# Nine weight casts in four parts of the GpSimd load queue in place of three

**Profile.** How to read it: one execution, slowest core, us unless ns; L and a number is a source line. 1 busy time by engine, 2 the same in 40 slices (tenths; PEclk the granted TensorE clock), 3 DMA queues, 4 the chain that set the end, 5 groups by cost and what they waited for, 6 DMA issues and landing times.

```text
span 1173.5 us, 19594 instructions; the slowest of 8 cores (1144.5 to 1173.5 us)
## 1 busy us (share of the span) xinstructions
PE 1048.7 (89%) x7106; PEld 585.8 (50%) x7106; DVE 434.3 (37%) x731; ACT 281.0 (24%) x487; POOL 233.5 (20%) x328
## 2 busy tenths in 40 slices
PE   5899998997999949989889969999999987987995
PEld 2344443432344413535568846655567666753442
DVE  0343434444668838301642111212212211122567
ACT  0110132342223315323721101111011111112234
POOL 7000320203001010062122222111112222226000
PEclk9999999998999979989999989999999999897998
DMA  9999999999999999779999999999999999998937
GB/s 143 170 178 164 154 181 128 141 122 145 152 173 140 152 165 174 112 187 178 169 167 180 166 195 157 180 192 204 219 210 221 198 214 221 212 215 266 168 98 190
DMA packets 99286, 205.29 MB, mean 175 GB/s; under 512 B 7601, under 2 KB 12465, under 8 KB 99186
## 3 DMA queue, kind: packets, MB, share of 16 engines
q0 software_dynamic: 78400, 165.70, 87.2%
q1 hardware_dynamic: 20786, 38.25, 11.7%
HBM read 310.61 MB, written 46.40 MB: 304 GB/s over the span
## 4 chain that ended last, share of the span: by engine, by line
PE 65%; DMA 25%; issue 3%; DVE 3%; another core or an unknown queue 2%; ACT 1%; POOL 1%; ACTq 0%; DVEq 0%; POOLq 0%; SPq 0%
PE bk L147 63%; DMA rC<-wts 11%; DMA rA<-x 4%; DMA ms<-x 3%; DMA rS<-wts 2%; DMA rE<-wts 2%; DMA rD<-wts 2%; PE bk L823 1%; DVE rA L155 1%; PE bk L751 1%; DVE ms L155 0%; DVE rA L1416 0%; ACT ms L151 0%; ACT rC L151 0%
## 5 line engine op out<-in xcount | busy, mean ns | idle before, releaser
L151 ACT ACTIVATE rC<-bk,sml 128x192 bf16<-128x192 f32 (+3 forms) x160 | 76.8, 481 | 379.9 <-PE bk L147 376.9
L147 PE MATMUL bk<-rC 128*128 128x512 bf16 (+5 forms) x928 | 154.1, 323 | 12.0 <-DMA rC<-wts 10.3
L147 PE MATMUL bk<-rD,rB 128*128 128x128 bf16 x2048 | 121.7, 221 | 11.7 <-DMA rD<-wts 9.3
L147 PEld LDWEIGHTS bk<-rD,rB 128*128 128x128 bf16 x2048 | 118.2, 99 | 17.9 <-issue 16.5
L147 PEld LDWEIGHTS bk<-rC 128*128 128x128 bf16 (+1 forms) x928 | 86.7, 99 | 73.4 <-issue 23.5
L155 DVE TENSOR_TENSOR rA<-rA,bk 128x512 f32<-128x512 f32 x64 | 43.7, 684 | 177.9 <-PE bk L147 177.9
L147 PE MATMUL bk<-rE,rC 128*128 128x512 bf16 (+1 forms) x424 | 97.2, 384 | 5.2 <-issue 1.7
L147 PE MATMUL bk<-rC,rE 128*128 128x192 bf16 (+3 forms) x608 | 84.1, 297 | 4.5 <-DMA rE<-wts 4.5
L147 PE MATMUL bk<-rD,rA 128*128 128x512 bf16 x256 | 61.4, 391 | 19.8 <-DMA rA<-x 19.8
L147 PEld LDWEIGHTS bk<-rC,rE 128*128 128x128 bf16 x608 | 56.7, 99 | 28.7 <-issue 6.0
L147 PEld LDWEIGHTS bk<-rE,rC 128*128 128x128 bf16 (+1 forms) x424 | 41.6, 100 | 56.7 <-issue 13.0
(11 more groups left out here) (153 smaller groups left out, 1262.9 us busy)
## 6 DMA issues: line engine op xcount, KB each, us to landing
rE<-wts POOLq DMA_DIRECT2D x62, 512.0 KB, 22.0
rC<-wts POOLq DMA_DIRECT2D x58, 512.0 KB, 23.4
wb<-wts POOLq DMA_DIRECT2D x36, 512.0 KB, 85.2
rD<-wts POOLq DMA_DIRECT2D x32, 512.0 KB, 23.0
rS<-wts POOLq DMA_DIRECT2D x30, 512.0 KB, 61.1
rA<-x POOLq DMA_DIRECT2D x16, 512.0 KB, 47.9
yd<-ms SPq DMA_DIRECT2D x16, 512.0 KB, 9.4
out<-rA SPq DMA_DIRECT2D x32, 256.0 KB, 3.9
```

Source lines behind the costliest of these rows:

```text
L147: return e.matmul(o, lt, r, start=a, stop=z, skip_group_check=skip)
L151: return e.activation(o, i, f, **kw)
```

**Timings so far.**

| what | value |
|---|---|
| median of 3 runs | 1176.97 us |
| profiled execution | 1175.1 us |
| its span, slowest core | 1173.5 us (cores 1144.5 to 1173.5) |
| TensorE busy | 1048.7 us, 89% |
| its longest waits by what ended them | loads into rC 26.9 us (11 times, longest 10.6), loads of x into rA 19.8 us |
| same wait for the first DN block on cores 0, 3, 4, 7 | 7.81, 8.31, 9.11, 18.07 us, and then two shorter ones |
| DMA engines 400 to 430, 430 to 480, 480 to 560, 560 to 640 us | 1.02, 1.07, 0.80, 1.07 busy |
| TensorE's granted clock 350 to 400, 400 to 430, 430 to 480 us | 1.00, 0.75, 0.95 |

**Reference program.**

```python
# x: (4, 2048, 2048) f32
q, k, v = x @ Wq.T + bq, x @ Wk.T + bk, x @ Wv.T + bv      # 16 heads, 4 kv heads, D = 128
sq, sk = elu(q) + 1, elu(k) + 1
attn = (sq @ (sk^T v)) / (sq . sum(sk) + 1e-6)             # linear attention, per head
x = layernorm(x + attn @ Wo.T)
h = x @ down_w + down_b                                     # 2048 -> 1024
gate, experts = top2(softmax(x @ router_w + router_b - cost))
moe = sum over the 8 experts e of gate * (gelu(gelu(h) @ w1_e + b1_e) @ w2_e + b2_e)
moe = moe + 0.1 * shared expert                             # hidden sizes 1024 to 4096
x = layernorm(x + moe @ up_w + up_b + gelu(x) @ core_w + core_b)
```

**Change tried.** The same nine blocks are cast, in the same order. Behind the third Wo block stands one in place of two, behind the fourth two in place of three, and the last two stand behind the ring's first three half blocks (two into C1 and one into M), ahead of the next three (B1 and D).

```diff
-CAST_PARTS = [CAST[0:4], CAST[4:6], CAST[6:9]]
+CAST_PARTS = [CAST[0:4], CAST[4:5], CAST[5:7], CAST[7:9]]
...
-        ring(RING[0:6])
+        ring(RING[0:3])
+        cast(CAST_PARTS[3])
+        ring(RING[3:6])
```

**After the run.** Faster: a run takes 1.1% less time than it did.

The changed kernel takes 1160.74 us (median of 4 runs, 1156.42 to 1162.67) against 1176.11 us of the kernel before (4 runs). The ratio is 0.9893, with a 95% interval of 0.9858 to 0.9927: 12.6 us by the ratio (1176.11 x 0.0107), 8.6 to 16.7 us by its interval. Some executions, whatever the kernel, show a lower granted clock on the cores of one die and a time some per cent longer; ratios and times here are of the others.

The account below looks back on a forecast made before the run. It took TensorE's wait for DN weights queued behind casts as the bound where the change acts. Waits of 16.6 us plus about 1 for clock, less about 1 for layer norm, gave about 16 of 1177: 1161 us, 8 in 10 within 1152 to 1171.

Parts of the forecast that it names:

- The wait that it named: Start of the down projection: TensorE's three waits for the first DN block, 16.6 us together, would leave the path.
- How early the block would come: DMA queue ahead of DN: eight pieces fewer, some 47 us (30 at 4 us each); 20 us enough for arrival at 411.
- The term that failed: Down projection: the layer norm's second half can hold it a few matmuls longer, giving about 1 us back.
- the sum: Whole kernel: removed waits, clock gain and layer-norm hold together make about 16 us of 1177.
- The slack behind: 480 to 560 us: DMA only 0.80 busy, so some 16 us of slack takes up the casts' shift.
- strongest case for the other side: Before the experts: casts meet ring loads and row scatters, TensorE waits 20 us or more, 1182 us; slower given 0.04.
- The clock: Start of the down projection: the 37 matmuls behind the wait ran slowly; without it about 1 us more gained.

**Why the prediction was right.**

**The wait that it named was the cause.** The prediction said that TensorE, at the end of Wo, waits for the first down-projection (DN) block, and that the block is late because the queue is still working off casts. The changed kernel has no such wait on any core (three waits of 16.6 us on core 5 before, 15.6 us on the mean of the cores). With only the last two cast blocks taken from ahead of DN, the ratio to the kernel before was 0.9887, as in the full change (0.9893); with all nine ahead of DN and only the third Wo block's cast moved it was 0.9998 and the waits were back. So the main cause of the 1.1% is shown: two blocks of casts no longer stand ahead of the DN block, which therefore is in SBUF when Wo ends.

**How early the block would come was sized well.** The prediction put a piece of a cast at 5.9 us, the eight pieces moved at 47 us, and said that 20 us would do. DN's first quarter took 70.0 us from issue to landing before and 21.4 us after the change (core 5): 48.6 us. One block (four pieces) was enough: with one block moved the kernel took 1158.38 us, ratio 0.987. The Trainium skill, DMA: Bandwidth & Descriptors, section "Two DMAs through the same engine are not ordered", says that within one queue of a DMA engine descriptors start in order; the trace agrees in that the landing of DN follows the number of casts ahead of it (70.0 us with nine blocks, 56.2 with eight, 21.4 with seven, all on core 5).

**The term that failed: what would hold the down projection next.** It was put at "about 1 us back" and at the layer norm. It is 6.9 us on the mean of the cores: two waits of about 3.8 and 3.1 us, on every core and in every run in which the DN block was in time. The program and VectorE's rows name the cause: the last two residual adds of Wo, which empty the PSUM banks of the first two DN tiles. VectorE works back to back there, 3.64 us for each Wo tile, and two adds are still open when TensorE ends Wo. The trace of the kernel before had them already: on core 5 Wo ended at 411.35 us and the adds at 414.75 and 418.39, behind the wait for the load, so the 6.9 us could have been read off ahead of time. With five cast blocks moved in place of two the wait is still 7.0 us, so an earlier load does not remove it; what a shorter VectorE chain would bring was not tried. So on the mean of the cores the removed wait is worth 8.8 us (15.6 less 6.9, before rounding), and on core 5 9.8 us of the 16.6.

**What filled the gap in the sum.** Wo ended 3.6 us earlier on the mean of the cores, which the prediction did not have. 8.8 and 3.6 make the 12.3 us by which the layer norm's statistics start earlier, and the measured ratio is worth 12.6 us. The mechanism of the 3.6 us is only partly shown. With five blocks behind the ring's first loads Wo ended 11 us earlier, and VectorE's waits for x fell from 11.4 us to none: casts do slow the loads of x, which come from another issuing engine. In the change those waits fell by only 1.1 us, and with nine blocks still ahead and only one cast block placed later Wo ended 1.7 us earlier too, so about half of the 3.6 us may be the difference from one execution to the next. The Trainium skill, same page, section "Issuing engines are not separate DMA queues", says that DMAs from different issuing engines run on the same 16 DMA engines and interleave; the trace agrees: x's second-half loads from SyncE took 13.9 us before, 8.3 after the change and 7.6 with five blocks moved (core 5). The gain does not hang on this: with one block moved these loads took 14.8 us, and the gain was there in full. Nor do all loads of x go this way: the last nine of the first half took 10.6 us before and 14.4 after the change.

**The slack behind was there, and it has an end.** The prediction let the shift of the casts vanish in the 0.80 busy share of DMA in 480 to 560 us. The share rose to 0.93, and on core 5 the lead of 14.5 us at the loads into D was 14.4 us at the start of the experts. Its strongest case for the other side, casts that meet the ring's loads and the row scatters, is a real mechanism with more casts: with five blocks there, TensorE waited 49.7 us for the scattered rows and the kernel was slower (ratio 1.0266).

**The clock did not give what was booked.** The prediction added about 1 us because the matmuls behind the long wait ran slowly. The wait that is left still stands ahead of them: the 39 DN matmuls up to the statistics took 11.0 us of TensorE's time before and 11.1 after on the mean of the cores, at a mean granted clock of 0.68 and 0.72 from the end of Wo to the statistics (core 5).

**The time itself was met in part by luck.** 1160.74 us was measured where 1161 had been said. Two terms of the sum were too favourable, the wait that comes back (6.9 us, not 1) and the clock (none, not 1), and the removed waits were taken from core 5 (16.6 us, where the mean of the cores is 15.6). An earlier Wo of 3.6 us, which the sum did not have, made up part of that: 12.3 us in place of about 16. The medians lie 15.4 us apart and the ratio is worth 12.6 us; with an interval from 8.6 to 16.7 us the measurement does not tell 12.3 from 16. Behind the experts' start the lead differs from core to core in the two profiled executions (at the last weight loads none on core 1, 10.0 us on core 0, 25.5 us on core 5), which the runs do not explain.

**What to carry to other kernels.**

Background copies in the same queue as urgent loads cost most where an urgent load has to queue behind them and comes late: here 36 copies ahead of it cost some 12 us and 32 nothing that could be measured against 28. Count the pieces between the copy and the next load that somebody waits for, at the landing times of the trace, and move just enough of them to a place where DMA has room. Before a removed wait is booked in full, look up which other waits the same instruction has, and how far the engines that serve them are behind. Room behind is finite (two blocks fitted here, five cost 2.7%), so check what stands next in the queue at the new place.

**What the runs showed of the hardware that was not expected.**

A cast piece from HBM to HBM (512 KB of bf16 written) held up the next load in its queue by 6.1 us (48.6 us for eight on core 5; on the mean of the cores 5.3 us each for the first four taken away and 7.2 for the next four). The second-half loads of x, from another issuing engine, went with the backlog: 13.9 to 16.0 us with nine or eight cast blocks ahead of DN, 7.6 to 8.7 us with seven or four (core 5). The profile named ScalarE for two waits that, by the program, VectorE ended: ScalarE's last operation ended 0.13 us after VectorE's (409.85 and 409.72 us), and the one that came last was named.
